# Expert numbers packed eight to a word, inputs of the last region in a place of their own, and table work in small pieces: an attention and mixture-of-experts block on one Trainium2 core

## The chip, the cores and the metric

One NeuronCore of a Trainium2 chip runs the whole program. The metric is the time of one execution on the device, in microseconds. A comparison of two kernels is made of several runs of each on the same chip.

## The reference, cut to what matters

```python
# x: (32, 128, 128), ctx: (32, 128, 128), 16 heads of 64, 8 experts of 128 -> 256 -> 128
def attention(query, key, value, Wq, Wk, Wv, Wo, bo):
    qh = (query @ Wq.T).reshape(b, q, 16, 64) / 8
    kh, vh = (key @ Wk.T).reshape(b, k, 16, 64), (value @ Wv.T).reshape(b, k, 16, 64)
    attn = softmax(einsum('bqhd,bkhd->bhqk', qh, kh))
    return einsum('bhqk,bkhd->bqhd', attn, vh).reshape(b, q, 1024) @ Wo.T + bo

def experts(x, router_w, w_gate, w_up, w_down):
    xt = x.reshape(-1, 128)                        # 4096 tokens
    topk_vals, topk_idx = top_k(xt @ router_w.T, 2)
    g = sigmoid(topk_vals); g = g / (g.sum(-1) + 1e-10)
    for e in range(8):
        ge = sum(where(topk_idx == e, g, 0), -1)
        h = silu(xt @ w_gate[e]) * (xt @ w_up[e])
        out += ge[:, None] * (h @ w_down[e])

x = x + tanh(g_xattn) * attention(layernorm(x), ctx, ctx, ...)
x = x + tanh(g_ffn) * experts(layernorm(x), ...)
```

## The kernel before, in words

**The attention part** (the first three quarters of the span) works through 32 batches in 16 units of two, in eight loop bodies written with the helper `body`. Its order of work is a table in `fills_at`. Beside the attention of later units each unit's tokens are normalised, the router's logits are formed, the best two experts of each token are selected (`select`), and GpSimd scatters each token's row twice (its normalised values, its destination and its gate: 130 numbers) into the array `sorted_rows` in HBM, ordered by expert. The rows of the first 14 units go to region 0 and those of the last two units to region 1, so that the expert part can start before the last unit's rows are placed.

**The expert part** works on tiles of 128 rows that belong to one expert each. Region 0 has NT[0] = 64 tiles, region 1 has NT[1] = 16, T = 80 in all, in bodies of RING = 8. Which expert a tile has and at which row it starts is known only at run time: VectorE computes two tables from the counts, `expert_of` and `first_row`. The work on them is in `count_ends`, `count_starts`, `find_experts` and `find_first_rows`; each operation of it is a `step`, which waits for the one before. For region 0 it is done in the last attention body (`body(LAST)`), for region 1 between the tiles of the expert part, in the `between` entries of VectorE's `tiles_body`: selection of the last unit at tile 20 (`select_last`), its ranks and the counts at tiles 28 to 30, gates and tables at tiles 36 to 38. The operations inserted at one tile run as a block between `gated` of one tile and `low` of a later one.

For tile t the engines do this:
- SyncE loads the tile's 128 rows into slot t % 8 of the ring `xt` (`load_tiles`, L484), after `y_ready` says that the tile eight before it is done. It reads eight starting rows at a time from `first_row` into registers (`load_values`, L377). The last region's loads are issued in a loop over two more bodies, tiles 64 to 79, in the same ring.
- TensorE transposes the rows (`turn`, L1068) into a single buffer, which needs that `low` of the tile before has read it (`xt_ready`). ScalarE makes the high part (`high`, L811), VectorE the low part (`low`, L1401).
- TensorE multiplies by the gate and up weights of the tile's expert in three products (`gate_up`, L889 to L891), ScalarE applies silu (L817), VectorE multiplies (`hidden`, L1408), TensorE transposes twice (`turn_hidden`, L1085), ScalarE moves (L823), TensorE multiplies by the down weights (`down`, L1093), VectorE scales by the gate (`gated`, L1415 and L1416), GpSimd scatters the 128 result rows to `results` (L675).
- TensorE's order within a tile is `turn(t + 1)`, `gate_up(t)`, `turn_hidden(t - 1)`, `down(t - 2)`.

The expert's number enters `gate_up` and `down` as a register, in the address of the weights. Before each stretch of HALF = 16 tiles TensorE's sequencer loads 18 numbers of `expert_of` (the 16 and the BEHIND = 2 before them) in one instruction, in `tiles_of`, by `load_values` (L377). The stretches are: tiles 0 to 15 and 16 to 31 written out, 32 to 63 in a loop of two rounds (L1123), 64 to 79 written out. The transposition, logits and ranks of the last batch and unit lie between the tiles 12, 16 and 24 (`fill("X2T" ...)`, `last_logits`, `fill("LAST RK" ...)`). ScalarE loads another function table for the last unit's gates and the silu table again after tile 23.

In the last region ScalarE also issues the loads of seven finished groups of results, 512 KB each (`early_results`), one a tile from tile 68 on (BESIDE = 4). VectorE adds the first two groups at tiles 78 and 79 (SOON = 2) and the others after the last tile; SyncE loads the eighth group when all scatters have landed; ScalarE stores.

## Time and profile before

| | |
|---|---|
| Three runs | 618.59, 623.65, 623.75 us, median 623.65 us |
| Profiled execution | 623.59 us, of which the span from first to last instruction is 621.8 us |
| Mean granted clock of TensorE | 0.976 of full speed |
| Busy: TensorE matmul, weight load | 575.0 us (92%), 502.6 us (81%) |
| Busy: VectorE, ScalarE, GpSimd | 451.4 us (73%), 434.3 us (70%), 286.8 us (46%) |
| First transposition of the expert part | at 468.65 us |

Durations come from the one profiled execution. Engines are PE (TensorE, with PEld for its weight loads), DVE (VectorE), ACT (ScalarE), POOL (GpSimd) and SP (SyncE); a "q" behind the name is the engine's sequencer, where register, branch and DMA-issuing instructions run. Times of the trace are microseconds from the start of the span. "L1068" is line 1068 of the kernel.

### The profile page before, as it was taken

Reading aid. Unit: us, or ns where it says so; the run is one execution under the profiler, and the core shown is the slowest. Engines: PE = TensorE matmul, PEld = TensorE weight load, DVE = VectorE, ACT = ScalarE, POOL = GpSimd, SP = SyncE. Lnnn points to the kernel's source line nnn. Section 1 sums busy time; section 2 is a strip of 40 time slices with the busy share of each in tenths; the row PEclk is TensorE's granted clock in tenths of the full one; section 3 lists DMA queues with packets and bytes.
Section 4 is the critical chain, followed back from the end, with each engine's and each line's share of the span. In section 5 each row is a group of like instructions: output and inputs, shape, how many; then the busy total and the mean of one; then the engine's idle time right before and its main releaser. Section 6 shows DMA issues by size and latency. Waiting matters only on the chain.

```text
span 621.8 us, 17809 instructions
## 1 busy us (share of the span) xinstructions
PE 575.0 (92%) x5099; PEld 502.6 (81%) x5100; DVE 451.4 (73%) x1398; ACT 434.3 (70%) x1630; POOL 286.8 (46%) x565
## 2 busy tenths in 40 slices
PE   3899999999999999999999999999778998989991
PEld 2788988988888898988889898888766887878770
DVE  3697787887878788777878877787654656756566
ACT  2498788887888788878788887878833565556550
POOL 4185436353352534435253442624425654557752
PEclk9999999999999999999999999999977999999996
DMA  8060000000000000000000110000021322253476
GB/s 228 14 171 18 2 19 19 21 25 18 25 18 17 17 21 27 11 25 17 17 17 25 34 35 9 17 0 19 28 61 39 89 76 70 74 141 99 115 276 186
DMA packets 41195, 33.28 MB, mean 54 GB/s; under 512 B 5305, under 2 KB 37185, under 8 KB 41153
## 3 DMA queue, kind: packets, MB, share of 16 engines
q1 hardware_dynamic: 30864, 17.43, 10.7%
q0 software_dynamic: 4608, 9.51, 4.6%
q10 hardware_dynamic: 5680, 5.84, 2.9%
q8 instruction: 20, 0.33, 0.2%
q14 instruction: 23, 0.18, 0.1%
HBM read 19.03 MB, written 13.73 MB: 53 GB/s over the span
## 4 chain that ended last, share of the span: by engine, by line
PE 86%; DVE 6%; DMA 3%; issue 3%; ACT 1%; POOL 1%; POOLq 0%; DVEq 0%; SPq 0%; ACTq 0%
PE m L997 10%; PE sa L972 10%; PE pj L928 10%; PE pj L889 10%; PE m L984 9%; PE pj L890 7%; PE pj L891 7%; PE pj L1093 5%; PE m L1068 2%; PE sa L889 2%; PE sb L889 1%; PE sa L891 1%; PE sa L890 1%; PE sb L891 1%; PE sb L890 1%
## 5 line engine op out<-in xcount | busy, mean ns | idle before, releaser
L675 POOL DMA_INDIRECT results<-p_buf,places x80 | 77.8, 972 | 51.3 <-DVE p_buf L1416 26.8
L725 ACT ACTIVATE p_buf<-sa,neg_maxa 128x128 f32<-128x128 f32 x256 | 94.3, 393 | 0.0
L735 ACT COPY pT_buf<-m 128x512 f32<-128x512 f32 x128 | 69.2, 600 | 33.0 <-PE m L984 33.0
L725 ACT ACTIVATE p_buf<-sb,neg_maxb 128x128 f32<-128x128 f32 x256 | 91.9, 376 | 0.0
L534 POOL TENSOR_SCALAR ve<-mv 128x1 f32<-128x1 f32 (+1 forms) x48 | 18.6, 388 | 148.7 <-DVE mv L1244 138.7
L619 POOL DMA_INDIRECT sorted_rows<-rows,slot x64 | 66.4, 1037 | 31.5 <-issue 17.8
L972 PE MATMUL sa<-qkT 64*128 64x128 f32 x512 | 73.9, 285 | 0.0
L972 PE MATMUL sb<-qkT 64*128 64x128 f32 x512 | 73.9, 285 | 0.0
L997 PE MATMUL m<-pT_buf,v 128*64 128x128 f32 x1024 | 70.9, 281 | 1.6 <-ACT pT_buf L735 1.6
L928 PE MATMUL pj<-woT,oT 128*128 128x128 f32 x512 | 67.5, 287 | 2.3 <-ACT oT L739 2.3
L972 PEld LDWEIGHTS sa<-qkT 64*128 64x128 f32 x512 | 61.7, 187 | 9.0 <-issue 2.9
L984 PE MATMUL m<-ident,p_buf 128*128 128x128 f32 x512 | 67.9, 275 | 0.4 <-ACT oT L739 0.4
L928 PEld LDWEIGHTS pj<-woT,oT 128*128 128x128 f32 x512 | 62.7, 200 | 3.4 <-issue 3.1
L997 PEld LDWEIGHTS m<-pT_buf,v 128*64 128x64 f32 x1024 | 55.4, 138 | 12.3 <-issue 8.2
L739 ACT COPY oT<-m 128x512 f32<-128x512 f32 x64 | 37.6, 587 | 37.4 <-PE m L997 37.3
L1213 DVE COPY qkT<-pj 128x512 f32<-128x512 f32 x64 | 43.7, 683 | 26.5 <-PE pj L891 26.5
L984 PEld LDWEIGHTS m<-ident,p_buf 128*128 128x128 f32 x512 | 59.1, 145 | 3.2 <-issue 1.1
L972 PEld LDWEIGHTS sb<-qkT 64*128 64x128 f32 x512 | 61.7, 187 | 0.0
L725 ACT ACTIVATION_READ_ACCUMULATOR p_buf<-sa,neg_maxa 128x1 f32 x256 | 59.6, 233 | 0.0
L725 ACT ACTIVATION_READ_ACCUMULATOR p_buf<-sb,neg_maxb 128x1 f32 x256 | 54.9, 215 | 0.0
L1093 PE MATMUL pj<-wd,p_buf 128*128 x320 | 48.9, 275 | 0.1
L709 ACT ACTIVATE qkT<-pj 128x512 f32<-128x512 f32 x64 | 39.7, 620 | 12.6 <-PE pj L891 11.9
(194 smaller groups left out, 1594.5 us busy)
## 6 DMA issues: line engine op xcount, KB each, us to landing
xt<-sorted_rows SPq DMA_DIRECT2D x80, 65.0 KB, 2.0
qkT<-results ACTq DMA_DIRECT2D x7, 512.0 KB, 5.7
x_in<-in_x SPq DMA_DIRECT2D x16, 128.0 KB, 2.2
c_in<-in_ctx SPq DMA_DIRECT2D x16, 128.0 KB, 2.2
out<-qkT ACTq DMA_DIRECT2D x8, 256.0 KB, 2.6
results<-p_buf,places POOLq DMA_INDIRECT x80, 2.2
sorted_rows<-pad_rows SPq DMA_DIRECT2D x2, 520.0 KB, 5.3
sorted_rows<-pad_rows SPq DMA_DIRECT2D x16, 65.0 KB
```

Of the source, the lines that this page charges most:

```text
L619: nc.gpsimd.indirect_dma_start(sorted_rows[n], bass.IndirectOffsetOnAxis(slot[:, us, b, k:k + 1], axis=0), rows[:, us * UB + b, k, :], Non ...
L675: nc.gpsimd.indirect_dma_start(results, bass.IndirectOffsetOnAxis(places[:, r:r + 1], axis=0), y[:, r, :], None)\
L725: op = nc.scalar.activation(p_buf[:, c, m % PRING, i * P:(i + 1) * P], s_ps[m % 2][c][:, i * P:(i + 1) * P], ACT.Exp, bias=neg_max[c][:, m ...
L735: nc.scalar.copy(pT_buf[:, c, :], mixed(j, c)[:, :]).then_inc(probsT_ready[c], 1)
L889: nc.tensor.matmul(outp, ll, rh, start=True, stop=False)
L890: nc.tensor.matmul(outp, lh, rl, start=False, stop=False)
L891: return nc.tensor.matmul(outp, lh, rh, start=False, stop=True)
L928: mm = nc.tensor.matmul(bank[:, 0:P], oT[:, o, i * P:(i + 1) * P], woT[:, 4 * o + i, :], start=o == 0 and i == 0, stop=o == OB - 1 and i == 3)
L972: mm = nc.tensor.matmul(s_ps[k % 2][c][:, i * P:(i + 1) * P], q[half, 4 * o + i, tok], kk[half, 4 * o + i, tok], start=True, stop=True)
L984: mm = nc.tensor.transpose(mixed(j, c)[:, i * P:(i + 1) * P], p_buf[:, c, j % PRING, i * P:(i + 1) * P], ident[:, :])
L997: mm = nc.tensor.matmul(mixed(j, 2)[c * HD:(c + 1) * HD, i * P:(i + 1) * P], v[:, j // US % BU, j // OB % UB, j % OB, at:at + HD], pT_buf[ ...
L1093: mm = nc.tensor.matmul(y_ps[r % 2][:, 0:P], hidT[:, r % 2, c * P:(c + 1) * P], wd_flat[:, bass.ds(e * (FC * P) + c * P, P)], start=c == 0 ...
```

## The change

Three things, with what they need:

1. `expert_of` (one number per tile) becomes `packed` (one word per eight tiles, the numbers weighted by powers of eight and added on VectorE). TensorE's bodies are eight tiles long; each loads two words and takes each number out by a shift and a mask in the sequencer. Tiles 0 to 23 are written out, 24 to 55 are a loop of four rounds, 56 to 79 are written out.
2. The sixteen tiles of the last region are loaded into `xt_late`, which lies over the attention's values `v`, each with a semaphore of its own. SyncE reads all sixteen starting rows at once and issues the sixteen loads without waiting for tiles.
3. The selection and table work of the last unit on VectorE are cut into thirteen pieces, three at tiles 19 to 21, five at 26 to 30 and five at 33 to 37, in place of one, three and three blocks. The results' loads on ScalarE begin at tile 69 (BESIDE = 5). VectorE's tiles 64 to 71 are written out.

```diff
-HALF = 2 * RING
-assert all(t % HALF == 0 for t in NT) and RING == E
+assert all(t % RING == 0 for t in NT) and RING == E
...
-BESIDE = 4
+BESIDE = 5
...
-PLAN_STEPS = 13
-CONSTS = 19
+PLAN_STEPS = 14
+CONSTS = 19 + 8
...
-        expert_of = sb("expert_of", [P, BEHIND + T], I32)
+        expert_at = sb("expert_at", [P, NT[0]])
+        weights = sb("weights", [P, NT[0]])
+        packed = sb("packed", [P, 1 + TB], I32)
...
+        xt_late = v[:, :, :, :, :].rearrange("p u b o d -> p (u b o d)")[:, 0:NT[1] * ROW]\
+            .rearrange("p (n w) -> p n w", w=ROW)
...
+        late_loaded = [sem(f"late_loaded{i}") for i in range(NT[1])]
...
-            with sp.Fori(NTB[0], TB) as it:
-                load_tiles(1, it)
+            starts = load_values(first_row[0:1, NT[0]:T], mybir.EngineType.SP, E * REGION[1] + (SPARE - 1) * P)
+            for i in range(NT[1]):
+                sp.dma_start(xt_late[:, i, :], sorted_rows[1][bass.ds(starts[i], P), :]).then_inc(late_loaded[i], 16)
...
-            nc.gpsimd.memset(expert_of[:, 0:BEHIND], 0).then_inc(consts_ready, 1)
+            nc.gpsimd.memset(packed[:, 0:1], 0).then_inc(consts_ready, 1)
+            for r in range(RING):
+                nc.gpsimd.memset(weights[:, :].rearrange("p (i r) -> p i r", r=RING)[:, :, r], float(E ** r))\
+                  .then_inc(consts_ready, 1)
...
-                pe.wait_ge(xt_loaded[r % RING], arrived)
+                late = isinstance(t, int) and t >= NT[0]
+                pe.wait_ge(late_loaded[t - NT[0]] if late else xt_loaded[r % RING], 16 if late else arrived)
                 if not (isinstance(t, int) and t < 1):
                     pe.wait_ge(xt_ready, t)
-                nc.tensor.transpose(xt_ps[:, 0:P], xt[:, r % RING, 0:P], ident[:, :]).then_inc(xt_turned, 1)
+                rows_in = xt_late[:, t - NT[0], 0:P] if late else xt[:, r % RING, 0:P]
+                nc.tensor.transpose(xt_ps[:, 0:P], rows_in, ident[:, :]).then_inc(xt_turned, 1)
...
-            def tiles_of(start, n, fixed=True, between=None):
-
-
-                experts = load_values(expert_of[0:1, bass.ds(start, BEHIND + n)], mybir.EngineType.PE, E - 1)
-                for r in range(n):
-                    t = start + r
+            def tiles_body(it, first=False, last=False, between=None):
+
+
+                words = load_values(packed[0:1, bass.ds(it, 2)], mybir.EngineType.PE, E ** RING - 1)
+                experts = [(words[w] >> (3 * r)) & (E - 1) for w in range(2) for r in range(RING)][RING - BEHIND:]
+                for r in range(RING):
+                    t = RING * it + r
                     if between and r in between:
                         between[r]()
-                    if not (fixed and t == T - 1):
-                        turn(t + 1, r + 1, 16 * ((start + r + 1) // RING) + 16 if fixed else
-                             2 * start + 16 * ((r + 1) // RING) + 16)
+                    if not (last and r == RING - 1):
+                        turn(t + 1, r + 1, 16 * (it + (r + 1) // RING) + 16)
                     gate_up(t, r, experts[BEHIND + r])
-                    if not (fixed and t < 1):
+                    if not (first and r < 1):
                         turn_hidden(t - 1, r - 1)
-                    if not (fixed and t < 2):
+                    if not (first and r < 2):
                         down(t - 2, r - 2, experts[BEHIND + r - 2])
                 return experts
...
-            tiles_of(0, HALF, between={RING + RING // 2: lambda: fill("X2T", 0, B - 1, LateFill(0), None)})
-            tiles_of(HALF, HALF, between={0: last_logits, RING: lambda: fill("LAST RK", 0, NUNIT - 1, LateFill(2), None)})
-            with pe.Fori(2, NT[0] // HALF) as half:
-                tiles_of(half * HALF, HALF, fixed=False)
+            tiles_body(0, first=True)
+            tiles_body(1, between={RING // 2: lambda: fill("X2T", 0, B - 1, LateFill(0), None)})
+            tiles_body(2, between={0: last_logits})
+            fill("LAST RK", 0, NUNIT - 1, LateFill(2), None)
+            with pe.Fori(3, NTB[0] - 1) as it:
+                tiles_body(it)
             pe.wait_ge(plan, 2 * PLAN_STEPS)
-            experts = tiles_of(NT[0], HALF)
+            for it in range(NTB[0] - 1, TB):
+                experts = tiles_body(it, last=it == TB - 1)
...
-            down(T - 2, T - 2, experts[BEHIND + HALF - 2])
-            down(T - 1, T - 1, experts[BEHIND + HALF - 1])
+            down(T - 2, T - 2, experts[BEHIND + RING - 2])
+            down(T - 1, T - 1, experts[BEHIND + RING - 1])
...
@@ -1160,24 +1173,41 @@
 
             def select(u, us, logits):
 
+                find_top(u, us, logits)
+                find_top_index(u, us)
+                mark_chosen(u, us)
+
...
                     wait_apart(dve, pj_moved[f.bank], f.moved)
...
+
+            def find_top_index(u, us):
+
...
                 op.then_inc(topi_ready, 1)
...
+
+            def mark_chosen(u, us):
+
                 dve.wait_ge(topf_ready, u + 1)
...
-            def gate_unit(u, us, earlier):
+            def gate_unit(u, us):
+
+                gate_weights(u, us)
+                gate_shares(u, us)
+
+            def gate_weights(u, us):
...
+
+            def gate_shares(u, us):
+
...
             def count_tiles(n):
 
+                find_ends(n)
                 count_ends(n)
                 count_starts(n)
 
-            def count_ends(n):
+            def find_ends(n):
 
                 step(nc.vector.tensor_copy(pads_at[:, n, :], row_ends[:, :]))
                 step(nc.vector.tensor_tensor(ends[:, :], row_ends[:, :], region_at[:, n, :], ALU.subtract))
+
+            def count_ends(n):
...
 
-                at = BEHIND + sum(NT[:n])
                 p = past[:, 0:NT[n], :]
                 step(nc.vector.tensor_tensor(p, tiles_upto[:, :].unsqueeze(1).to_broadcast([P, NT[n], E]),
                                              iota_t[:, 0:NT[n], :], ALU.is_le))
                 step(nc.vector.tensor_reduce(tile_e[:, 0:NT[n]], p, AX.X, ALU.add))
-                step(nc.vector.tensor_scalar(expert_of[:, at:at + NT[n]], tile_e[:, 0:NT[n]], float(E - 1), None, ALU.min))
+                step(nc.vector.scalar_tensor_tensor(out=expert_at[:, 0:NT[n]], in0=tile_e[:, 0:NT[n]], scalar=float(E - 1),
+                                                    in1=weights[:, 0:NT[n]], op0=ALU.min, op1=ALU.mult))
+                at = 1 + sum(NTB[:n])
+                with nc.allow_low_precision(reason="whole numbers below 2^24 are exact in float32"):
+                    step(nc.vector.tensor_reduce(packed[:, at:at + NTB[n]],
+                                                 expert_at[:, 0:NT[n]].rearrange("p (i r) -> p i r", r=RING), AX.X, ALU.add))
...
-                at = sum(NT[:n])
-                p, e = past[:, 0:NT[n], :], tile_e[:, 0:NT[n]]
+                count_before(n)
+                place_rows(n)
+
+            def count_before(n):
+
+                p = past[:, 0:NT[n], :]
                 step(nc.vector.tensor_tensor(p, p, tiles[:, :].unsqueeze(1).to_broadcast([P, NT[n], E]), ALU.mult))
                 step(nc.vector.tensor_reduce(tile_before[:, 0:NT[n]], p, AX.X, ALU.add))
+
+            def place_rows(n):
+
+                at, e = sum(NT[:n]), tile_e[:, 0:NT[n]]
...
+                late = isinstance(t, int) and t >= NT[0]
+                tile = xt_late[:, t - NT[0], :] if late else xt[:, r % RING, :]
+                nc.vector.tensor_copy(places[:, r % RING:r % RING + 1], tile[:, DEST:DEST + 1].bitcast(U32))
+                nc.vector.tensor_scalar(y[:, r % RING, :], y_ps[r % 2][:, 0:P], tile[:, GATE:GATE + 1], None,
...
-            def select_last():
+            def last_top():
                 move("LG", 0, B - 1, LateFill(1), BB - 1)
-                select(NUNIT - 1, BU - 1, [LAST.find("LG", 0, STEPS - 1), LateFill(1)])
+                find_top(NUNIT - 1, BU - 1, [LAST.find("LG", 0, STEPS - 1), LateFill(1)])
+
+            def last_chosen():
+                mark_chosen(NUNIT - 1, BU - 1)
                 dve.wait_ge(slots_ready, NUNIT - 1)
                 dve.wait_ge(chosen_ready, NUNIT)
                 nc.vector.tensor_tensor(count[:, :, :], chosen[:, BU - 1, :, 0, :], chosen[:, BU - 1, :, 1, :], ALU.add)\
                   .then_inc(last_count, 1)
 
-            def rank_last():
+            def last_row_ends():
                 f = LateFill(2)
                 dve.wait_ge(pj_full, f.full)
                 dve.wait_ge(plan, PLAN_STEPS)
                 nc.vector.tensor_copy(row_ends[:, :], fill_ps[f.bank][:, UB * E:(UB + 1) * E]).then_inc(late_ends, 1)
-                move("RK", 0, NUNIT - 1, f, BU - 1)
+
+            def last_slots():
+                move("RK", 0, NUNIT - 1, LateFill(2), BU - 1)
                 dve.wait_ge(late_ends, 1)
 
-            tiles_body(2, between={RING // 2: select_last})
-            tiles_body(3, between={RING // 2: rank_last, RING // 2 + 1: lambda: count_ends(1),
-                                   RING // 2 + 2: lambda: count_starts(1)})
-            tiles_body(4, between={RING // 2: lambda: gate_unit(NUNIT - 1, BU - 1, None),
-                                   RING // 2 + 1: lambda: find_experts(1),
-                                   RING // 2 + 2: lambda: find_first_rows(1)})
-            with dve.Fori(5, TB - 1) as it:
+            tiles_body(2, between={3: last_top, 4: lambda: find_top_index(NUNIT - 1, BU - 1), 5: last_chosen})
+            tiles_body(3, between={2: last_row_ends, 3: last_slots, 4: lambda: find_ends(1), 5: lambda: count_ends(1),
+                                   6: lambda: count_starts(1)})
+            tiles_body(4, between={1: lambda: gate_weights(NUNIT - 1, BU - 1), 2: lambda: gate_shares(NUNIT - 1, BU - 1),
+                                   3: lambda: find_experts(1), 4: lambda: count_before(1), 5: lambda: place_rows(1)})
+            with dve.Fori(5, NTB[0]) as it:
                 tiles_body(it)
+            tiles_body(NTB[0])
             tiles_body(TB - 1, last=True)
             gated(T - 2, T - 2, 16 * (TB - 1))
             gated(T - 1, T - 1, 16 * (TB - 1))
```

## Rows read from the trace of the kernel before

**Rows 1.** The page, chain that ended last, share of the span by engine

```profile
PE 86%; DVE 6%; DMA 3%; issue 3%; ACT 1%; POOL 1%; POOLq 0%; DVEq 0%; SPq 0%; ACTq 0%
```

**Rows 2.** Register loads (L377), ns min/median/max, first and last start; third: 490 to 500 us

```profile
L377 PEldq TENSOR_LOAD <-expert_of x5: 1604/1660/1783, 468.7 to 577.9; - x5
L377 SPq TENSOR_LOAD <-first_row x10: 524/532/1440, 460.2 to 584.5; - x10
...
L377 PEldq TENSOR_LOAD <-expert_of x1: 1612/1612/1612, 495.2 to 495.2; - x1
```

**Rows 3.** TensorE's transpositions around its table loads: start us, us; first: the chain

```profile
469.74 0.88 issue
...
494.40 0.27 PE L1068 MATMUL m<-ident,xt 128*128 128x128 f32 x1
...
498.76 0.27 PE L1068 MATMUL m<-ident,xt 128*128 128x128 f32 x1
...
524.04 0.30 PE L1068 MATMUL m<-ident,xt 128*128 128x128 f32 x1 [0.26 <-DVE xtT_lo L1401]
...
528.68 0.27 PE L1068 MATMUL m<-ident,xt 128*128 128x128 f32 x1
...
551.11 0.32 PE L1068 MATMUL m<-ident,xt 128*128 128x128 f32 x1
...
556.23 0.27 PE L1068 MATMUL m<-ident,xt 128*128 128x128 f32 x1
...
576.88 0.27 PE L1068 MATMUL m<-ident,xt 128*128 128x128 f32 x1
...
581.42 0.27 PE L1068 MATMUL m<-ident,xt 128*128 128x128 f32 x1
```

**Rows 4.** TensorE's sequencer: branch, fused register operations, single operation (columns as rows 2)

```profile
L1123 PEldq COMPARE_BRANCH  x2: 76/142/209, 552.1 to 577.7; - x2
...
L889 PEldq FUSED_REGOPS  x80: 46/46/51, 470.7 to 604.7; - x80
...
L890 PEldq ALU_OP  x80: 32/32/36, 470.8 to 604.8; - x80
```

**Rows 5.** Transpositions around VectorE's inserted work

```profile
509.08 0.27 PE L1068 MATMUL m<-ident,xt 128*128 128x128 f32 x1
...
521.97 0.27 PE L1068 MATMUL m<-ident,xt 128*128 128x128 f32 x1
...
543.52 0.27 PE L1068 MATMUL m<-ident,xt 128*128 128x128 f32 x1
```

**Rows 6.** VectorE's inserted stretches: from:to, us, busy (x), clock, DMA share, GB/s

```profile
505.27:506.97 1.70, 1.23 (x11) 1.00 0.32 92
522.58:523.60 1.02, 0.88 (x5) 1.00 0.31 86
535.18:536.29 1.11, 0.97 (x6) 1.00 0.31 96
535.18:535.95 0.77, 0.67 (x4) 1.00 0.20 53
537.14:537.99 0.85, 0.75 (x4) 1.00 0.23 77
538.91:540.03 1.12, 0.98 (x5) 1.00 0.17 59
```

**Rows 7.** The last region's transpositions, and the chain's piece in it

```profile
593.39 0.27 PE L1068 MATMUL m<-ident,xt 128*128 128x128 f32 x1
...
589.64 5.95 DMA xt<-sorted_rows
...
602.41 0.27 PE L1068 MATMUL m<-ident,xt 128*128 128x128 f32 x1
```

**Rows 8.** Waits ahead of TensorE in the last attention body and of GpSimd at the start

```profile
458.45 0.35 PE L932 MATMUL pj<-ident,rows 128*128 128x128 f32 x1 [2.01 <-DVE rows L1157]
...
18.10 0.23 POOL L534 TENSOR_SCALAR ve<-mv 128x2 f32<-128x2 f32 x1 [2.55 <-DVE mv L1142]
```

More of the change, by code:

```diff
@@ L1161, in select, with find_top @@
             def select(u, us, logits):
+                find_top(u, us, logits)
+                find_top_index(u, us)
+                mark_chosen(u, us)
+            def find_top(u, us, logits):
                 for f in logits:
@@ L1388, in body @@
                     if q == 3 and not (bd.first and us == 0):
-                        gate_unit(bd.unit(us - 1), (us + 1) % BU, None)
+                        gate_unit(bd.unit(us - 1), (us + 1) % BU)
             body(FIRST)
@@ L1414, in gated @@
                     dve.wait_ge(y_scattered[r % RING], earlier)
-                nc.vector.tensor_copy(places[:, r % RING:r % RING + 1], xt[:, r % RING, DEST:DEST + 1].bitcast(U32))
-                nc.vector.tensor_scalar(y[:, r % RING, :], y_ps[r % 2][:, 0:P], xt[:, r % RING, GATE:GATE + 1], None,
+                late = isinstance(t, int) and t >= NT[0]
+                tile = xt_late[:, t - NT[0], :] if late else xt[:, r % RING, :]
+                nc.vector.tensor_copy(places[:, r % RING:r % RING + 1], tile[:, DEST:DEST + 1].bitcast(U32))
+                nc.vector.tensor_scalar(y[:, r % RING, :], y_ps[r % 2][:, 0:P], tile[:, GATE:GATE + 1], None,
                                         ALU.mult).then_inc(y_ready, 1)
```

## The prediction

> **What bounds the kernel now.** I read the page first: the chain of work that ended last lies 86% on TensorE and 3% in "issue" [rows 1]. The last quarter of the span, where the expert layer's 80 tiles run, is the only part the change touches, so I read there: the sequencer's rows for the table loads [rows 2], then TensorE's transpositions (L1068, one a tile) in order of time, then VectorE between them. The reader is to see a metronome. From 556.23 to 576.88 us fourteen tiles start 1.475 us apart [rows 3]; 80 of them would be 118 us, and whatever the layer takes beyond that can be read off as excess over 1.475 us a tile. It sits in four kinds of places, and the change aims at three (the fourth, ScalarE's function tables and the late ranks' small matmuls near tile 24, stays).
>
> **Part A, the expert numbers.** TensorE's sequencer loads 18 numbers at a time, five times; one load takes 1.60 to 1.78 us [rows 2]. What it exposes is read from the starts of the transpositions around it [rows 3], each interval less its number of tiles times 1.475:
> - first load, beside the first tile: 0.88 us of "issue". TensorE's clock is low there, so I count 0.7.
> - before tile 16: 494.40 to 498.76 is 4.36 for two tiles, excess 1.41; about 0.2 of it are the logits' products, which stay: 1.2.
> - before tile 32: 524.04 to 528.68, 4.64 for two: 1.7.
> - before tile 48, the loop's back edge: 551.11 to 556.23, 5.12 for two: 2.2.
> - before tile 64: 576.88 to 581.42, 4.54 for two: 1.6.
>
> Sum 7.4 us. After it there are ten loads, of two numbers. What is a short load's price? The rows have 18 numbers on TensorE at 1.66 us (92 ns each) and 8 on SyncE at 0.53 (66 ns each) [rows 2]. In proportion two cost 0.18; if it were nearly all a fixed price it would be 0.53, the nearest row. I take 0.35, midway, and keep 0.18 and 0.53 as ends.
> How much of it is hidden: the load before tile 16 begins at 495.2 [rows 2], when the next transposition, due 1.475 after 494.40, is still 0.68 us off; some 0.15 passes between a load's end and the transposition (577.9 + 1.66 against 579.71). So TensorE's queued work hides a load of up to 0.5 us between bodies written out (before tiles 8, 16, 64, 72); the one at tile 24 lies beside the late ranks' matmuls and ScalarE's table loads. These five cost 0. At the loop's exit (tile 56) the load starts later, 577.9 with the next transposition due at 578.35, so that only 0.3 is hidden; with the restart I count 0.3.
> The loop now takes one body of eight, four rounds, three back edges instead of one. The branch that is taken takes 0.21 us, the one that falls through 0.08 [rows 4], and the tile before 48 had an excess 0.6 us above that before 64. Its 2.2 less the 1.31 us by which the load shrinks and less its own 0.12 over the median leaves 0.75; I take 0.7 for each edge, ends 0.3 and 0.9. New costs: 3 x 0.7 + 0.3 = 2.4. Part A gives 7.4 - 2.4 = 5.0 us; with both ends, 3.9 to 6.4.
>
> The Trainium skill (DMA: Bandwidth & Descriptors, "Latency and other measured facts") gives a tensor load a floor of about 600 ns, which speaks against halving the length of a load and doubling their number. The 0.53 us of the eight-number row lies a little below it; no row here has a load of two. By it the sum would be some 1.6 us less (rival 1).
>
> **Unpacking.** Each matmul address that depends on the expert is one fused register instruction of 46 ns, and one more operation of 32 ns for the low weights [rows 4]; a shift and a mask come on top for each of ten experts per eight tiles. Inside the fused instruction they are nearly free; on their own they are two instructions per expert, and the first starts of L889's and L890's rows, 470.7 and 470.8, put such instructions about 0.1 us apart. That is 0.25 us of sequencer time a tile. The sequencer is some 0.5 us ahead of TensorE (above), so I count 0. If that cover were gone, each 0.1 us exposed in every tile costs 8 us: this is the third rival.
>
> **Part B, table work in pieces.** VectorE has slack between a gated result and the next `low`. The three stretches with table work, by excess: tiles 20 and 21, from 498.76 to 509.08, 10.32 for six tiles: 1.47; the tile from 521.97 to 524.04: 0.60; tiles around 36, from 528.68 to 543.52, 14.84 for nine: 1.57 [rows 3, 5]. Sum 3.6 us. VectorE's inserted stretches are 1.70, 1.02, 1.11, 0.85 and 1.12 us long [rows 6], together 5.8: so each of the five insertions had (5.8 - 3.6)/5 = 0.43 us hidden. Now the same work (with the short ones at tiles 26 and 30, about 0.4 and 0.5) is cut into thirteen pieces on thirteen tiles, with one reduction more (0.2). Three stay longer than 0.43: the gates' first half 0.77 [rows 6], finding the experts 0.85 + 0.2, counting the rows before, a bit over half of 1.12, 0.65. They cost 0.34 + 0.62 + 0.22 = 1.2. The other ten share 4.4 us, 0.44 each, and lie at the edge; 0.5 in all. B costs 1.7 in place of 3.6: gain 1.9, ends 0.5 (small pieces each restart TensorE late) and 3.1 (0.55 us of slack each).
>
> **Part C, the last region's inputs.** Tiles 72 to 79 reuse the ring, so their loads leave when tiles 64 to 71 are done, together with seven 512 KB loads of results. One takes 5.95 us, and from 593.39 to 602.41 five tiles take 9.02, excess 1.64 [rows 7]. With their own place all sixteen loads are issued about 0.5 us apart after tile 56's result, some seven tiles before use. On SyncE the load of 16 numbers (about 1.1 us at 66 ns) goes ahead of them and nothing urgent is behind. Gain 1.6, ends 0 and 1.8. The results' loads begin one tile later and aren't needed before tile 78: 0, at most one tile (1.5 us) if ScalarE must wait at their head for the scatters.
>
> **Part D, what is added elsewhere.** In the last attention body the added reduction (0.2) stands ahead of the selection for which TensorE then waits 2.0 us [rows 8]: minus 0.2, ends 0 and 0.4. Eight more memsets on GpSimd at the start: even at 0.23 us each they are 1.8, and GpSimd idles 2.55 before its next work [rows 8]; 0.
>
> **Sum.** 5.0 + 1.9 + 1.6 - 0.2 = 8.3 us. The profiled execution took 623.59 us (span 621.8 and 1.8 around it), which is the median of the runs, 623.65, to 0.06. Forecast: 623.6 - 8.3 = 615.3 us. What lies behind the last tile, its scatter, the last load of results, the sums and the stores, only moves along. Its own range, from the ends above taken not all at once: 612.5 to 617.3.
>
> **The rivals.**
> 1. A load has mostly a fixed price. For: eight numbers cost 0.53. Against: eighteen cost three times that. With 0.53, a body written out is just at the edge of its cover (0.53 + 0.15 against 0.68) and pays a restart of 0.1, four times; the exit pays 0.3, the edges 0.9 each: 3.4 in place of 2.4, time 616.3. By the page's 600 ns it would be 616.9. Chance 0.14.
> 2. VectorE's slack is gone, not spread: one `low` late makes each following piece late too. For: VectorE's stretches are chains of waits, busy 1.23 of 1.70 us. Against: after the stretches it idles again within a tile. B gives nothing: 617.2. Chance 0.10.
> 3. The other side: the sequencer becomes the bound. Place: the unpacking between the wait for `low` and the first product of gate and up in every tile. Price: 0.2 us exposed a tile is 16 us, time 631.3; it decides from 8.3/80 = 0.104 us a tile. For: the instructions are on the shortest path after a wait. Against: it runs 0.5 us ahead. Chance 0.06.
> 4. C doesn't do what it says: the sixteen loads crowd the scatters, or ScalarE waits at the head of the results' loads for just as long. 616.9. Chance 0.08.
>
> The forecast has 0.62. A difference of 1%, 6.2 us, is about what a measurement of this kernel can tell from none, as the three runs lie 618.59 to 623.75 apart. Faster by over 1% (under 617.4) holds the forecast and most of rivals 1, 2 and 4 taken singly, but not two together: 0.73. Within 1%: 0.21. Slower: 0.06. The range reaches up to 620.5 for two of the rivals at once and down to 609 for full gains and the spread of the runs.
>
> **What would show it.** Ten TensorE load rows of 0.2 to 0.5 us; transpositions 1.475 us apart in the steady stretches (if 1.55 or more, rival 3); no "issue" piece over 0.3 us but at three back edges; VectorE's pieces with at most 0.6 us of excess each; no wait of L1068 for `xt_late`. The stretch from the first transposition to the last product is shorter by 8 to 9 us. It is wrong if it shrinks by under 5 or by over 11 us, or if the attention part moves by over 1 us.

## The result, and the profile after

The changed kernel takes 619.85 us in the median of 16 runs (616.24 to 621.22), the kernel before 622.01 in the median of 16 (618.59 to 623.78). The ratio is 0.9956, with a 95% interval of 0.9936 to 0.9977: 2.7 us shorter, from 1.4 to 4.0. The forecast was 8.3 us and 615.3; its base was the median of the first three runs, 623.65, which sixteen runs put at 622.01. The profiled executions are 623.59 us before and 618.94 after (spans 621.8 and 617.1), so 4.7 us apart.

The chain's shares, against [rows 1]: TensorE 86% to 89%, "issue" 3% to 2%.

```profile
PE 89%; DVE 5%; DMA 2%; issue 2%; ACT 1%; POOL 1%; POOLq 0%; SPq 0%; DVEq 0%; ACTq 0%
```

The register loads, against [rows 2] (ns min/median/max, first and last start). TensorE's row is the one to read: ten loads of two numbers take 0.56 us each, not the 0.35 of the forecast.

```profile
L381 PEldq TENSOR_LOAD <-packed x10: 534/558/730, 467.7 to 587.7; - x10
L381 SPq TENSOR_LOAD <-first_row x9: 522/534/1572, 459.2 to 568.2; - x9
```

TensorE's transpositions after, against [rows 3] (start us, us, the idle time before it): tile 8, then 48 to 50 around the loop's last way back, then 56 to 58 around its exit, and the last.

```profile
480.73 0.27 PE L1078 MATMUL m<-ident,xt 128*128 128x128 f32 x1
...
548.46 0.32 PE L1078 MATMUL m<-ident,xt 128*128 128x128 f32 x1
...
550.86 0.32 PE L1078 MATMUL m<-ident,xt 128*128 128x128 f32 x1 [0.33 <-issue]
...
552.64 0.27 PE L1078 MATMUL m<-ident,xt 128*128 128x128 f32 x1
...
561.70 0.27 PE L1078 MATMUL m<-ident,xt 128*128 128x128 f32 x1
...
563.40 0.30 PE L1078 MATMUL m<-ident,xt 128*128 128x128 f32 x1
...
565.19 0.27 PE L1078 MATMUL m<-ident,xt 128*128 128x128 f32 x1
...
597.65 0.27 PE L1078 MATMUL m<-ident,v 128*128 128x128 f32 x1
```

From 548.46 to 550.86 the excess over 1.475 is 0.93 us, from 550.86 to 552.64 it is 0.31. Before, the two tiles at 48 had 2.2. At the exit: 0.23 and 0.31, where before there was no load and no excess.

**One ruler for all kernels.** The first eight tiles run while the granted clock rises: in after it is 0.50 of full speed (1.2 GHz) from 460 to 473 us and 1.00 (2.4 GHz) from 476 us on. They take 12.1 to 13.6 us, and differ by 0.9 us in equal code. Two rows of the windows view, of after and of a later experiment whose code is the same up to there, show it (from:to, us, busy of PE, PEld, DVE, ACT and POOL with their instructions, granted clock, DMA share, GB/s). The mean clock of the first eight tiles is 0.75 of full speed in the one and 0.82 in the other, and 1.00 behind tile 8:

```profile
467.72:480.73 13.01, 12.24 (x62) 9.95 (x62) 5.87 (x23) 6.16 (x21) 8.52 (x15) 0.75 0.19 47
480.73:597.65 116.92, 113.96 (x727) 95.46 (x726) 73.98 (x319) 67.74 (x219) 72.05 (x76) 1.00 0.42 117
```

The same window of the experiment with the ring for all tiles (p6, below):

```profile
465.63:477.77 12.14, 11.36 (x62) 9.16 (x63) 5.77 (x23) 6.02 (x21) 8.55 (x15) 0.82 0.20 51
```

So kernels are compared by the stretch from the transposition of tile 8 to that of tile 79, called **the stretch** from here on: 71 tiles, 104.7 us at 1.475. The first number behind the colon pair is its length. The kernel before:

```profile
482.20:602.41 120.21, 111.90 (x727) 95.32 (x726) 74.34 (x318) 67.78 (x219) 72.31 (x77) 1.00 0.42 120
```

120.21 before, 116.92 after: 3.3 us shorter. The whole layer, first to last transposition, is 3.8 us shorter (133.76 and 129.93). The rest of the 4.7 is the attention part, where the layer began at 468.65 and begins at 467.72; over all profiled executions told of here it begins anywhere from 465.4 to 469.6, with nearly the same code ahead of it. That 0.9 us is therefore read as no effect of the change.

**Where the excess sits.** The excess over 1.475, worked out from the 72 starts of each timeline, falls into three sums: *head*, the eight intervals that begin at tiles 8, 16, 32, 40, 48, 56, 64 and 72 (a body's load lies in them); *second*, the eight intervals behind those; *rest*, everything else, the late ranks at tile 24 included. Each row of the table is one profiled execution; only the ratios come from several runs.

| kernel | stretch us | head | second | rest | ratio to before (95%) |
|---|---|---|---|---|---|
| before | 120.21 | 6.69 | 1.01 | 7.79 | |
| after | 116.92 | 3.21 | 2.34 | 6.65 | 0.9956 (0.9936 to 0.9977) |
| p4 packing alone | 119.39 | 3.30 | 2.34 | 9.02 | 0.9995 (0.9966 to 1.0025) |
| p5 no pieces | 118.42 | 3.55 | 2.37 | 7.78 | 0.9977 (0.9953 to 1.0001) |
| p6 ring for all | 118.80 | 3.29 | 2.41 | 8.37 | 0.9942 (0.9914 to 0.9969) |
| p1 ten numbers | 117.40 | 7.01 | 1.58 | 4.09 | 0.9959 (0.9933 to 0.9985) |
| p2 written out | 116.33 | 1.79 | 2.38 | 7.43 | 0.9936 (0.9908 to 0.9963) |
| p3 one load | 113.13 | 0.95 | 0.78 | 6.68 | 0.9897 (0.9862 to 0.9933) |
| q3 eight numbers | 123.04 | 12.15 | 1.63 | 4.53 | 1.0059 (1.0034 to 1.0083) |
| r1 divided | 114.39 | 2.82 | 2.09 | 4.75 | 0.9930 (0.9896 to 0.9963) |
| r4 more unpacking | 119.93 | 3.19 | 2.97 | 9.04 | 0.9999 (0.9980 to 1.0018) |
| r2 one load, divided | 112.06 | 0.97 | 0.65 | 5.72 | 0.9886 (0.9853 to 0.9919) |
| r3 eight in line | 111.82 | 0.93 | 1.57 | 4.59 | 0.9856 (0.9818 to 0.9893) |

The first two lines already say where the gain was lost. *Head* shrank by 3.5 us, but *second* grew by 1.3, and *rest*, where two parts of the change were to give 3.5 us, shrank by 1.1 only. The intervals of the ratios are about 0.3% (1.7 us) to either side, so shares below 2 us are read from the stretch.

The sequencer's rows answer to [rows 4]. For each tile there are two more single operations ahead of gate and up (L897), and 36 more in all ahead of down (L1103); each takes 36 ns.

```profile
L897 PEldq ALU_OP  x150: 36/36/41, 469.0 to 600.1; - x150
...
L897 PEldq FUSED_REGOPS  x80: 46/46/51, 469.1 to 600.2; - x80
...
L1103 PEldq ALU_OP  x36: 36/36/41, 483.0 to 590.9; - x36
```

The row's 36 ns is not the whole price: the first start of the operations is 469.0 and that of the fused instruction behind them 469.1, so one such instruction moves the next by about 0.1 us. The Trainium skill (Perfetto Trace Analysis, "Sequencer-only Instruction (DRAIN, etc)") says that the profile holds only the execution of such an instruction, not its fetch and decode ahead; the starts agree with it.

### The profile page after: what moved, and what is told of

Its sections match the earlier page's. It is cut to its first block, busy times and chain, and to the rows that moved or that the text cites. A ratio compares the mean times of both kernels' runs of the same rounds, so it can differ in the third digit from the quotient of the medians.

```text
span 617.1 us, 17985 instructions
## 1 busy us (share of the span) xinstructions
PE 575.5 (93%) x5099; PEld 501.0 (81%) x5100; DVE 451.7 (73%) x1400; ACT 433.8 (70%) x1630; POOL 288.4 (47%) x573
## 4 chain that ended last, share of the span: by engine, by line
PE 89%; DVE 5%; DMA 2%; issue 2%; ACT 1%; POOL 1%; POOLq 0%; SPq 0%; DVEq 0%; ACTq 0%
PE m L1005 10%; PE sa L980 10%; PE pj L936 10%; PE pj L897 10%; PE m L992 9%; PE pj L898 7%; PE pj L899 7%; PE pj L1103 5%; PE sa L897 2%; PE sb L897 2%; PE m L1078 2%; PE sb L899 2%; PE sa L899 1%; PE sa L898 1%; PE sb L898 1%
## 5 line engine op out<-in xcount | busy, mean ns | idle before, releaser
L539 POOL TENSOR_SCALAR ve<-mv 128x1 f32<-128x1 f32 (+1 forms) x48 | 20.2, 421 | 149.0 <-DVE mv L1277 138.6
L1103 PE MATMUL pj<-wd,p_buf 128*128 x320 | 49.1, 276 | 0.1
L717 ACT ACTIVATE qkT<-pj 128x512 f32<-128x512 f32 x64 | 39.7, 620 | 11.2 <-PE pj L899 10.6
```

The source lines that it names most:

```text
L1103: mm = nc.tensor.matmul(y_ps[r % 2][:, 0:P], hidT[:, r % 2, c * P:(c + 1) * P], wd_flat[:, bass.ds(e * (FC * P) + c * P, P)], start=c == 0 ...
```

## The experiments

Theory of the forecast: packing gains 5.0 us, unpacking is hidden. Its rivals at this point: each load has a fixed price that a short load keeps; the way back of the loop is dear; the unpacking costs sequencer time that is on the path; or B and C gave less than they should.

**p4, the packing alone.** The kernel before with the packed table and bodies of eight tiles, and with B and C left as before:

```
+words = load_values(packed[0:1, bass.ds(it, 2)], mybir.EngineType.PE, E ** RING - 1)
+experts = [(words[w] >> (3 * r)) & (E - 1) for w in range(2) for r in range(RING)][RING - BEHIND:]
-experts = load_values(expert_of[0:1, bass.ds(start, BEHIND + n)], mybir.EngineType.PE, E - 1)
```

> The kernel before with the packed table alone: bodies of eight tiles, one load of two numbers each, unpacking in the sequencer; ring, late inputs and table work as before. Expert layer from the first to the last transposition: 133.76 us before, 129.93 us after. Theory of the forecast (packing is worth 5.0 us of layer, and another part gave it back): 128.8 us. Theory of the load's fixed price (each of nine loads behind the first still costs 0.3 to 1.2 us, so packing by itself is worth little): 132.5 us, that is 1.3 us less than before, and the kernel's time within 0.4% of before.

Its stretch, the row of the windows view:

```profile
482.99:602.38 119.39, 114.32 (x728) 95.52 (x726) 74.42 (x319) 67.74 (x219) 72.97 (x77) 1.00 0.42 121
```

The layer is 132.75 us, 1.0 shorter than before (0.8 in the stretch). The forecast's size for part A falls: *head* gained 3.4 us, *second* gave back 1.3 and *rest* 1.2.

**p5 and p6, one other part undone each.** p5 puts VectorE's work back into the long stretches of before; p6 puts the last sixteen input tiles back into the ring.

```
p5: -tiles_body(2, between={3: last_top, 4: ..., 5: last_chosen})     (and 3, 4 alike)
    +tiles_body(2, between={RING // 2: select_last})
p6: -rows_in = xt_late[:, t - NT[0], 0:P] if late else xt[:, r % RING, 0:P]
    +rows_in = xt[:, r % RING, 0:P]           (loads by load_tiles(1, it) again)
```

With the ring, VectorE's tiles 64 to 71 also go back into its loop.

> The kernel after with the second region's table work and the last unit's router work in the long stretches of before (packing and late inputs stay). Expert layer after: 129.93 us. The forecast's size for the pieces (1.9 us): 131.8 us. The excess of the transpositions at tiles 22, 31 and 36 to 40 (before against after, the loads' share taken off) puts it at 1.0 to 1.4 us: 131.1 us. Rival, that the long stretches were covered anyway: 130.2 us or less.

> The kernel after with the last region's sixteen input tiles in the ring again (packing and pieces stay). If the ring's late transfers cost what the forecast says: the excess at tiles 74 to 78 comes back, 1.4 to 1.6 us, and the layer is 131.4 us against 129.93 us. Rival (with the other parts in place the ring is no longer late, or something else waits there too): 130.3 us or less.

The stretch of p5:

```profile
480.22:598.64 118.42, 113.97 (x728) 95.39 (x727) 74.26 (x319) 67.73 (x219) 72.03 (x76) 1.00 0.42 117
```

And of p6:

```profile
477.77:596.56 118.79, 115.05 (x727) 95.61 (x726) 74.05 (x319) 67.82 (x219) 73.16 (x77) 1.00 0.43 120
```

B is worth 1.5 us of the stretch and C 1.9. Of each, some lies at tile 47, whose interval has an excess of 0.45 us in p5 and 0.33 in p6, and 0.03 in after and 0.01 in p4: the input of tile 48 comes late in the two. p6 runs the code of after up to there, so for C that part is chance; for B it is likely, and isn't shown. In p5's timeline:

```profile
549.41 0.33 PE L1078 MATMUL m<-ident,xt 128*128 128x128 f32 x1 [0.28 <-DMA xt<-sorted_rows]
```

Without that interval B is worth 1.1 and C 1.6 us, together 2.7, and after is 2.5 us shorter than p4. So the shares add up to the whole: A 0.8, B and C 2.5, in the stretch. C came out as forecast there, with 1.3 us of it at tiles 74 to 78 (excess 1.64 before, 1.34 in p6, 0.04 in after), B at 1.1 in place of 1.9; most of the gap is in A. The runs don't confirm C: p6's ratio to before, 0.9942, is even a little below after's 0.9956. So C is shown in the stretch of one trace each, and not in the kernel's time.

**p1, ten plain numbers.** The same bodies as after; ten numbers are loaded and nothing is unpacked, and VectorE's step that adds up the words becomes one that writes the numbers.

```
-words = load_values(packed[0:1, bass.ds(it, 2)], mybir.EngineType.PE, E ** RING - 1)
-experts = [(words[w] >> (3 * r)) & (E - 1) for w in range(2) for r in range(RING)][RING - BEHIND:]
+experts = load_values(expert_of[0:1, bass.ds(RING * it, BEHIND + RING)], mybir.EngineType.PE, E - 1)
```

> The kernel after, but each body of eight tiles loads its ten experts as ten numbers, and nothing is unpacked. If the unpacking is what costs (the 2.5 register operations a tile, 0.24 us of the sequencer): the small excesses of 0.1 to 0.3 us inside the bodies go, and the layer is 1 to 1.5 us shorter than the 129.93 us of after, with loads of about 0.6 us. If a load is paid by the number (two took 0.55 us, eighteen 1.66 us, so ten some 1.0 us by the straight line): 0.5 us more at each of nine loads, and the layer is 134 us.

TensorE's loads in p1, and behind them its stretch:

```profile
L382 PEldq TENSOR_LOAD <-expert_of x10: 1079/1112/1264, 468.9 to 589.0; - x10
```

```profile
481.95:599.35 117.40, 110.70 (x727) 94.84 (x726) 73.98 (x319) 67.84 (x219) 72.09 (x76) 1.00 0.42 119
```

Both theories of the expectation are right, and they cancel. The loads are twice as long (1.11 us), so *head* is 3.8 us more than in after; without unpacking, *second* is 0.8 us less and *rest* 2.6 less. The whole differs by 0.5 us. Loading two numbers instead of ten bought 3.8 us, and unpacking them cost 3.3.

**p2 and p3, fewer ways back and fewer loads.** p2 writes out the bodies of the loop; p3 also loads all numbers of a region at once, nine and then two.

```
p2: -with pe.Fori(3, NTB[0] - 1) as it:
    +for it in range(3, NTB[0] - 1):
p3: +all_words = list(load_values(packed[0:1, 0:1 + NTB[0]], mybir.EngineType.PE, E ** RING - 1))
    -words = load_values(packed[0:1, bass.ds(it, 2)], mybir.EngineType.PE, E ** RING - 1)
    +words = all_words[it:it + 2]
```

> The kernel after, with TensorE's four bodies of the loop written out, so without back edges; ten loads and the unpacking stay. Theory that the way back (branch 0.21 us, then register work for the waits) makes a load dear: the excess at tiles 32, 40 and 48 falls from 0.95, 1.07 and 1.24 us to the 0.5 us of the loads that stand in written-out code, and the layer is 1.8 us shorter: 128.1 us. Rival, that it is the load alone or that longer code has to be fetched: 129.5 to 131 us.

> The kernel after, with TensorE's bodies written out and one load for each region (nine numbers at the layer's start, two ahead of tile 64) in place of ten; the unpacking stays. Theory of the load's fixed price: excess at tiles 8, 16, 32, 40, 48, 56 and 72 goes, 5.1 us, and some 0.3 us at tile 24; the layer is 124.5 us and the kernel 0.9% faster than before beyond what the change gave. If the unpacking carries the loss, its hitches stay and grow, and the layer is 128 us or more.

The stretch of p2, and then that of p3:

```profile
481.14:597.47 116.33, 113.51 (x728) 95.25 (x726) 73.93 (x319) 67.83 (x219) 72.07 (x76) 1.00 0.42 119
```

```profile
477.56:590.69 113.13, 110.92 (x727) 94.59 (x726) 73.62 (x319) 67.72 (x219) 71.82 (x76) 1.00 0.44 123
```

p2's layer is 128.60 us, but 0.7 of its 1.3 us lies in the first eight tiles. *Head* fell by 1.4 as expected (excess at tiles 32, 40 and 48: 0.23, 0.49 and 0.38, in after 0.65, 0.77 and 0.93, so some 0.4 us for a way back). *Rest* took back 0.8: 0.4 at tiles 36 to 38, beside VectorE's table work, and 0.5 at tiles 46 and 47, just ahead of tile 48's load. So the loop is a small part of it. p3 takes away all but two loads and gives 3.8 us against after, 3.2 against p2: *head* and *second* together fall from 5.6 to 1.7. Its layer, 125.26 us, misses the expected 124.5 by 0.8: its *rest* is that of after, so the unpacking and the table work still stand in it.

**q3 and r3, eight plain numbers.** Bodies written out; each loads its own eight experts and carries the last two of the body before in registers. The two differ in the table alone: q3's begins two places later (and is two numbers longer), so each load begins at place 2 of a group of eight; r3's begin at place 0.

```
q3: +carried[:] = carried[-BEHIND:] + list(load_values(expert_of[0:1, BEHIND + RING * it:BEHIND + RING * (it + 1)], ...))
r3: +carried[:] = carried[-BEHIND:] + list(load_values(expert_of[0:1, RING * it:RING * (it + 1)], ...))
```

> TensorE's bodies written out; each loads its eight experts as eight plain numbers and carries the last two of the body before in registers; nothing is packed or unpacked. The base is the written-out kernel with packing, layer 128.60 us, loads of two numbers 0.55 us. Theory that a load is priced by groups of eight numbers (2 and 8: 0.53 to 0.55 us; 9 and 10: 1.03 to 1.13 us; 18: 1.60 to 1.78 us): the loads take 0.54 us as the packed ones do, and with the unpacking's hitches gone (0.1 us in the second tile of each body and 0.1 to 0.3 us behind it) the layer is 126.8 us. Theory that each number costs (0.07 us, from two and eighteen numbers): loads of 1.0 us, 3.5 us more, less the hitches: 130.5 us.

> The kernel that loads eight plain numbers and carries two in registers (loads of 1.95 us, layer 136.58 us), with the table moved by two places so that every load begins at a multiple of eight numbers. If the place in the table made the load dear: loads of 0.54 us and a layer of 126.8 us. If it is the registers they go to (two of the body before are held, so the eight free ones are not side by side): loads of 1.95 us again and 136.6 us.

The rows of q3, loads and stretch:

```profile
L382 PEldq TENSOR_LOAD <-expert_of x10: 1948/1968/2117, 467.1 to 592.4; - x10
```

```profile
480.66:603.70 123.04, 111.66 (x728) 95.24 (x727) 74.14 (x319) 67.84 (x219) 72.24 (x76) 1.00 0.42 114
```

And the rows of r3:

```profile
L382 PEldq TENSOR_LOAD <-expert_of x10: 593/596/773, 469.2 to 584.6; - x10
```

```profile
482.55:594.37 111.82, 110.40 (x727) 94.90 (x726) 73.89 (x319) 67.73 (x219) 72.02 (x76) 1.00 0.44 123
```

My expectation for q3 fell twice over: neither groups of eight (0.54 us) nor a price by the number (1.0) gives 1.97 us. r3 settles that it is the table and not the registers: from a multiple of eight the same load takes 0.60 us. The pair is also the cleanest test of a load's price on the path. Each load is 1.37 us shorter, and *head* is 11.2 us less over eight bodies, 1.40 each: what a load is longer than its cover is paid in full. A load of 0.60 us costs next to nothing at a head (0.93 us for eight). How much is covered can be read at tile 8, which stands in written-out code in every kernel. The loads there, in r3, p1 and q3:

```profile
L382 PEldq TENSOR_LOAD <-expert_of x1: 606/606/606, 483.3 to 483.3; - x1
...
L382 PEldq TENSOR_LOAD <-expert_of x1: 1095/1095/1095, 482.7 to 482.7; - x1
...
L382 PEldq TENSOR_LOAD <-expert_of x1: 1955/1955/1955, 481.4 to 481.4; - x1
```

The excess of the interval is 0.07, 0.56 and 1.43 us, so each time the load less 0.53. That is the cover of a load, as the forecast had it (0.5 us). What stays for each load is 0.2 us in the second tile.

Against p2, whose loads of two numbers take as long (0.61 us), r3 has 4.5 us less, 3.6 of it in *second* and *rest*. Of these, 0.5 are the tiles 46 and 47; the other 3.1 are the unpacking again. The layer is 125.15 us, below the 126.8 expected.

**r1 and r4, the unpacking by itself.** r1 unpacks by division and remainder, r4 masks once more; nothing else differs from after.

```
r1: (words[w] // E ** r) % E
r4: ((words[w] >> (3 * r)) & (8 * E - 1)) & (E - 1)
```

> The kernel after, unpacking with a division and a remainder in place of a shift and a mask: the compiler puts both, with the two multiplications and the addition of the address, into one fused register instruction, so that the 2.5 extra register instructions a tile (0.24 us of the sequencer) go while loads, bodies and table stay. Theory that the unpacking costs what the second to eighth tile of a body lost against plain numbers (3.1 us summed over the layer): 126.9 us of layer against 129.93 us. Rival, that the unpacking lies beside the matmuls as the forecast had it: 129.9 us.

> The kernel after with one more masking operation for each use of an expert (some 2 more register instructions a tile, 0.19 us of the sequencer). If the sequencer's slack is the limit near the loads only (0.35 us a body for 0.24 us a tile): 2.5 us more, 132.4 us. If the slack is used up everywhere (rival 3 of the forecast): 0.1 us or more in each of 80 tiles, 138 us. If the unpacking is hidden: 129.9 us.

The rows of r1, its fused instruction and the stretch (there are no single operations of L897 any more):

```profile
L897 PEldq FUSED_REGOPS  x80: 101/141/168, 470.8 to 599.6; - x80
```

```profile
482.90:597.29 114.39, 111.75 (x728) 95.08 (x727) 73.84 (x319) 67.81 (x219) 72.15 (x76) 1.00 0.43 121
```

And the rows of r4:

```profile
L897 PEldq ALU_OP  x230: 32/36/41, 470.1 to 604.8; - x115
```

```profile
482.31:602.24 119.93, 116.05 (x728) 95.65 (x726) 74.14 (x319) 67.75 (x219) 71.98 (x77) 1.00 0.41 116
```

One operation more at each use costs 3.0 us of the stretch, and the division, which joins the address's own fused instruction but stretches it from 46 to 141 ns, saves 2.5. Less, the same, more unpacking gives 114.4, 116.9 and 119.9 us: the dose works in both directions, in *second* and *rest* while *head* moves by 0.4 at most. The layers are 127.77 us (126.9 expected, for a division at no cost) and 133.39 (132.4 expected). That the unpacking lies beside the matmuls everywhere is refuted. So is rival 3 in its full size, since 3.0 us over 71 tiles is 0.04 us each.

Where the unpacking is paid can be seen in TensorE's timelines. The transposition and the first product of the second tile behind a load (start us, us), in p1, r1, after and r4:

```profile
483.98 0.30 PE L1079 MATMUL m<-ident,xt 128*128 128x128 f32 x1 [0.40 <-issue]
484.21 0.50 PE L898 MATMUL sa<-wgu_hi,xtT_lo 128*128 x1
...
484.39 0.30 PE L1078 MATMUL m<-ident,xt 128*128 128x128 f32 x1
484.68 0.49 PE L897 MATMUL sa<-wgu_hi,xtT_lo 128*128 x1
...
482.22 0.30 PE L1078 MATMUL m<-ident,xt 128*128 128x128 f32 x1
482.55 0.50 PE L897 MATMUL sa<-wgu_hi,xtT_lo 128*128 x1
...
483.85 0.30 PE L1078 MATMUL m<-ident,xt 128*128 128x128 f32 x1
484.26 0.50 PE L897 MATMUL sa<-wgu_hi,xtT_lo 128*128 x1
```

The product starts 0.23, 0.29, 0.33 and 0.41 us behind the transposition: the address's register instructions stand between the two. In the steady stretch of after, at tile 28, it starts 0.03 us behind, in spite of the same unpacking:

```profile
514.91 0.27 PE L1078 MATMUL m<-ident,xt 128*128 128x128 f32 x1
514.94 0.48 PE L897 MATMUL sb<-wgu_hi,xtT_lo 128*128 x1
```

A stall that no load causes does the same. At tile 26, behind the late ranks, the excess is 0.19 us in p1, 0.28 in r1, 0.38 in after and 0.49 in r4.

**r2, one load and division.** p3 with r1's unpacking.

> The written-out kernel with one load for each region (layer 125.26 us), unpacking by division and remainder. Both costs gone: the small excesses left inside its bodies (0.1 to 0.2 us a body, and part of those in the first and second tile) go, and the layer is 124.0 us, the kernel 1.2% faster than before. If the division itself is slow in the sequencer: 125.3 us or more.

Its stretch:

```profile
481.96:594.02 112.06, 110.55 (x727) 94.63 (x726) 73.80 (x319) 67.73 (x219) 72.03 (x76) 1.00 0.44 123
```

1.1 us shorter than p3 in the stretch, as expected; the layer, 125.17 us, misses the 124.0 because its first eight tiles took 1.0 us longer than p3's. It ends where r3 does.

**q4, an attempt that measured nothing of its own.** Each body was to load its two numbers twice.

> TensorE's bodies written out with packing, and each body loads its two numbers twice, one load behind the other. Base 128.60 us of layer. If the matrix work queued ahead (0.5 us) is used up by the first load, the second is paid in full: nine times 0.54 us, 133.5 us. If two loads overlap or the queue still covers part: under 131.5 us.

The trace has ten loads of TensorE, not twenty: the load whose numbers nobody uses was left out of the program. What ran was p2 again, and its stretch, 116.22 against 116.33 us, shows how well the ruler repeats.

## Why the prediction was wrong

The forecast's sum was 8.3 us. The layer shrank by 3.8 and the runs show 1.4 to 4.0 in all, so it was wrong by its own rule (it is wrong if the layer shrinks by under 5 us). By its steps:

- **"Unpacking ... so I count 0"** failed, and is most of the miss. The instructions and their price were right: separate, 0.1 us apart, about 0.25 us a tile. So was the 0.5 us by which the sequencer runs ahead, as the cover of a load (0.53 measured). What failed is that this lead, read at the end of a steady stretch, was taken to cover the unpacking in every tile. Behind each load, and behind a stall like that ahead of tile 26, the sequencer has no lead, and there added instructions stand on the path (0.1 us more in the second tile of after than of p1) until the lead is won back. From tile 40 on the third to eighth tiles of a body have no excess in p1 (0.01 us at most); in after some have 0.06 to 0.15, and in r4 up to 0.24. In after this costs 3.3 us (p1) or, with the division, at least 2.5 (r1). With the packing alone it is some 1.9: *second* and *rest* grew by 2.5 us in p4, of which 0.6 is the catching up that eight loads cost without unpacking too (1.58 and 1.57 in p1 and r3, 1.01 before).
- **The second tile behind a load** was no term of the sum. It costs 0.2 us for each load, whatever the load holds, so halving the bodies could not be free even where the load itself was hidden. Going from five loads to ten cost 0.6 us by this alone.
- **"I take 0.35" for a load of two numbers**: measured 0.56, at the fixed price of rival 1. It made up under 1 us of the miss. *Head* in after is 3.2 us where the forecast had 2.4 for its new costs: the three ways back cost 0.65, 0.77 and 0.93 (0.7 forecast), the exit 0.23 (0.3), and the written-out bodies at 8, 16, 64 and 72 came to 0.02, 0.22, 0.14 and 0.26 (0). The Trainium skill gives a floor of about 600 ns for such a load (DMA: Bandwidth & Descriptors, "Latency and other measured facts"). The measured median lies 0.04 us below that; the midpoint that I took between two rows was 0.21 too low.
- **Part A** as a whole, then: forecast 5.0, of which 4.3 in the stretch (6.7 of *head* before less the 2.4), measured 0.8. The missing 3.5 are the unpacking (1.9), the second tiles (0.6) and the larger *head* (3.3 in p4, 0.9 over the 2.4). The first load was to give 0.7 more; the first eight tiles took 13.54 us before and 13.37 in p4, where the clock also has a hand.
- **Part B**: forecast 1.9, measured 1.1. VectorE's longest piece shrank as expected (excess of the interval at tile 22: 1.26 before, 0.41 after), while those around tile 36 gave nothing: the intervals at tiles 36 to 40 have 1.88 us in p5 and 1.92 in after. The unpacking takes a share of B's gain: at tile 22 the long stretch costs 1.26 us with unpacking (p5) and without (before), the pieces 0.41 with it (after) and 0.22 without (p1).
- **Part C**: forecast 1.6, measured 1.6 to 1.9 in the stretch, and not confirmed by the runs. The rows of after show what was to be seen, no wait for `xt_late`; the longest transposition of the sixteen is 301 ns, and TensorE's idle time before L1078 from 532 us on has no DMA in it:

```profile
L1078 PE MATMUL m<-ident,v x16: 272/273/301, 574.4 to 597.7; 128*128 128x128 f32 x16
...
  issue: 2.0, 5
  DVE xtT_lo L1450: 0.9, 2
```

- **Part D**: forecast -0.2. The wait of [rows 8] for the router's rows grew from 2.01 to 2.29 us, the size expected, but the attention part varies by 4 us from one execution to the next, so the total can't confirm it:

```profile
457.51 0.45 PE L940 MATMUL pj<-ident,rows 128*128 128x128 f32 x1 [2.29 <-DVE rows L1170]
```

- **The signs it gave for checking**: spacing in the steady stretches was to be 1.475 us, or 1.55 and more if rival 3 held. It is 1.475 in most tiles and up to 1.63 in a few behind each load, which is between the two signs. Of the rivals, 1 was right about the load and worth 1 us, 3 named the right mechanism with five times the size, and both were priced as all or nothing.

What stays open: why a load that begins at place 2 of a group of eight takes 1.97 us (whether the place, the address behind it, or both, as the table is also two numbers longer). In after the load at tile 56 takes the words 7 and 8, so over a border of eight places, in 0.54 us; the border alone is therefore not a likely cause. Also open are C's worth in the kernel's time, and why the attention part's length varies.

## What to carry to other kernels

A lead of one engine over another is not a constant to be read at one quiet place: work added to a sequencer is free only where the lead exists, and here a long load or a late input of TensorE used it up. So count the stalls, and price each added instruction by its spacing between starts (0.1 us here, for a row that says 36 ns) in the tile behind each of them, with something more for the tiles that catch up. And before compressing what is loaded, ask for the load's price by count and by place. Here two numbers took 0.56 us and eight plain ones in line 0.60, which needed no unpacking: the kernel with eight (r3, bodies written out) takes 613.34 us in the median of 4 runs, ratio 0.9856 (0.9818 to 0.9893) to before. That is below the whole interval of after (0.9936 to 0.9977). One load for a region (p3, r2) comes close to it, and the runs don't tell the three apart.

## What was not expected of the hardware

- A load of registers on TensorE: 2 numbers 0.56 us, 8 from a multiple of eight 0.60, 10 from a multiple of eight 1.11, 18 about 1.66 [rows 2], and 8 that begin two places behind a multiple of eight 1.97.
- A shift and a mask are two register instructions of their own, about 0.1 us each from start to start; a division and a remainder join the fused instruction that computes the address, which then takes 141 ns instead of 46. The division was the cheaper way.
- Tiles 0 to 7 took 12.14 us at a mean granted clock of 0.82 and 13.01 at 0.75, with the same instructions. In the slower one the clock was at 0.50 (1.2 GHz) until some 473 us; TensorE had waited 2.29 us for the last router's rows, until 457.5 us.
